# Gate search and weight splitting moved beside the experts of token block 0, and an FP4 network without loops

## The diff under test

In the experts' stage the gate stage disappears as a stage of its own. Its rounds, weight tiles and the first block's experts are put into one order, two steps of experts to a round. The gates are not known during block 0, so ScalarE copies block 0's expert outputs from PSUM to SBUF (`keep`, 8 copies), and VectorE weighs them during block 1, together with block 1's own; gate rows leave for DRAM and come back during block 1, and three quarters of the tokens' low parts are made there as well. The turn back at a block's end now stands behind the third step of the next block. All 8 blocks are written out without loops.

In the FP4 network the loops are written out, the tokens are read in place (the GpSimd copy `fp_xs` is gone), the first three blocks are expanded ahead instead of two, `silu` and `up` get two buffers, `hid` three, and GpSimd's last product of a block waits for the fourth quantizing operation of the block before.

```diff
                 @block.tensor
                 def _(pe):
+                    def total(n, width):
+                        pe.wait_ge(counted, n)
+                        pe.matmul(bank[T_BANK][:, 0:width], const[:, C_ONES:C_ONES + P], count[:, 0:width], start=True,
+                                  stop=True).then_inc(summed, 1)
+
+                    def weights(m):
+                        if m > 0:
+                            pe.wait_ge(w_split, m)
+                        for k, raw in enumerate(tile_of(m)[0]):
+                            last = pe.transpose(bank[G_BANK][:, k * P:(k + 1) * P], raw, ident)
+                        last.then_inc(w_full, 1)
...
+                    logits_of(pe, LNCH - 1).then_inc(l_full, 1)
+                    weights(0)
+                    weights(1)
+                    total(1, 1)
+                    weights(2)
+                    total(2, 3)
                     for n in range(LAG):
                         hidden(0, n)
-                    blocks(pe, phase)
+                    for i in range(1, NSTEP):
+                        if i + 2 < NW:
+                            weights(i + 2)
+                        step(0, 2 * i - 2)
+                        total(i + 2, 3)
+                        step(0, 2 * i - 1)
+                    total(NSTEP + 2, 1)
+                    for k in range(2 * NSTEP - 2, NCH):
+                        step(0, k)
+                        if k >= NCH - 2:
+                            gates_of(k - (NCH - 2))
+                    for tb in range(1, NI):
+                        for k in steps(tb):
+                            step(tb, k)
+                            if tb == 1 and k % 2 == 0 and k // 2 + 2 < NI:
+                                gates_of(k // 2 + 2)
+                            if tb == 2 and k == 1:
+                                turn(0)
+                            elif tb == 2 and k == 5:
+                                turn(1)
+                            elif tb > 2 and k == 2:
+                                turn(tb - 1)
+                    for n in range(NCH - LAG, NCH):
+                        down(NI - 1, n)
+                    turn(NI - 1)
...
                 @block.scalar
                 def _(act):
...
+                    def keep(e):
+                        act.wait_ge(h_used, (e + 1) * CH)
+                        act.activation(kept[:, e, :], bank[4 + e % 2][:, :], ACT.Identity).then_inc(y_kept, 1)
...
+                    for i in range(1, NSTEP):
+                        if i + 2 < NW:
+                            split(i + 2)
+                        step(0, 2 * i - 2)
+                        if i > 2 and i % 2 == 1:
+                            keep((i - 3) // 2)
+                        step(0, 2 * i - 1)
...
                 @block.vector
                 def _(dve):
...
+                    for i in range(1, NSTEP):
+                        if i > 1:
+                            candidates(3, uniti[:, :])
+                            units()
+                        low(*chunk(0, 2 * i - 2))
+                        decide(i)
+                        low(*chunk(0, 2 * i - 1))
...
+                    for tb in range(1, NI):
+                        for k in steps(tb):
+                            if tb == 1:
+
+                                if k >= 6 and k % 4 == 2:
+                                    combine(1, (k - 6) // 4)
+                                elif k >= 8 and k % 4 == 0:
+                                    combine(0, k // 4 - 2)
+                                elif k in (29, 31):
+                                    combine(0, (k - 17) // 2)
+                                elif k in (3, 5, 7):
+                                    low_parts((k - 1) // 2)
...
+                            low(*chunk(tb, k))
...
                 @block.gpsimd
                 def _(pool):
-                    def fetch(n, par):
...
-                        pool.tensor_copy(xs[:, par, :], xnT[:, at]).then_inc(x_ready, 1)
-
-                    def gate(n, par):
-
+                    def gate(n):
+
+
+
+                        if n == 2:
+                            pool.wait_ge(q_ready, 1)
+                        elif n > 2:
+                            pool.wait_ge(x_done, n - 2)
                         for k in range(4):
+                            if n > 0 and k == 3:
+                                pool.wait_ge(chain, (n - 1) * 7 + 4)
                             pool.wait_ge(gu_ready, n * 4 + (k + 1))
-                            pool.tensor_tensor(hid[:, par, k, :], silu[:, k, :], up[:, k, :], ALU.mult).then_inc(h_ready, 1)
...
+                            pool.tensor_tensor(hid[:, n % 3, k, :], silu[:, n % 2, k, :], up[:, n % 2, k, :],
+                                               ALU.mult).then_inc(h_ready, 1)
```

More of the change, by code:

```diff
@@ L780, in build @@
             xl = sbf("xl", [P, TOK], F32R)
-            gT = sbf("gT", [E, TOK])
+            GT = 4
+            gT = sbf("gT", [E, GT, 512])
             gates = nc.dram_tensor("gates", (E, TOK), F32, kind="Internal").ap()
-            g_out = sem("g_out")
+            g_out = [sem(f"g_out{k}") for k in range(3)]
             turned, stored = sem("turned"), sem("stored")
@@ L815, in build @@
             layernorm("ln2", lambda sp: None, tensor, lambda act: None, vector, follow=logits_of)
[L819 to L938, removed]
-                                v.step(dve.tensor_tensor(key[:, :], key[:, :], more[:, :], ALU.bitwise_or))
-                            v.leave(NSTEP // STEPS)
-                        v.step(dve.scalar_tensor_tensor(out=cand[:, 0:1], in0=one[:, :], scalar=key[:, 0:1],
-                                                        in1=flip[:, :], op0=ALU.bitwise_or, op1=ALU.bitwise_xor))
-                        dve.tensor_scalar(below[:, 0], logits[:, :], cand[:, 0:1].bitcast(F32), None, ALU.is_lt,
-                                          ALU.add, accum_out=count[:, 0:1]).then_inc(counted, 1)
-                        dve.wait_ge(summed, NSTEP + 2)
-                        v.step(dve.tensor_scalar(more[:, :], bank[1][:, 0:1], KTH - 0.5, 1.0, ALU.is_le, ALU.mult))
-                        v.step(dve.tensor_tensor(key[:, :], key[:, :], more[:, :], ALU.bitwise_or))
-                        v.step(dve.tensor_tensor(cand[:, 0:1], key[:, :], flip[:, :], ALU.bitwise_xor))
-                        dve.scalar_tensor_tensor(out=gate[:, :], in0=logits[:, :], scalar=cand[:, 0:1].bitcast(F32),
-                                                 in1=logits[:, :], op0=ALU.is_ge, op1=ALU.mult).then_inc(g_ready, 1)
-                        for c in range(LNCH):
-                            part = slice(c * LNT * P, (c + 1) * LNT * P)
-                            dve.wait_ge(xh_ready, c + 1)
-                            dve.tensor_tensor(xl[:, part], xnT[:, part], xh[:, part].bitcast(F32), ALU.subtract)
@@ new lines, in build @@
+            logits = sbf("logits", [P, NT * E])
+            below = sbf("below", [P, 3, NT * E])
+            gate = sbf("gate", [P, NT * E])
+            count = sbf("count", [P, 3])
+            unitf = sbf("unitf", [P, 3])
+            uniti = sbf("uniti", [P, 3], I32)
+            flip = sbf("flip", [P, 1], I32)
+            key = sbf("key", [P, 1], I32)
+            cand = sbf("cand", [P, 3], I32)
+            passed = sbf("passed", [P, 3])
+            times = sbf("times", [P, 1])
+            one = sbf("one", [P, 1], I32)
@@ L961, in build @@
             LAG = 3
+            NSTEP = 15
+            NW = NCH // 2
+            hid = sbf("hid", [P, 4, NB])
             hh = sbf("hh", [P, 4, NB], F32R)
             hl = sbf("hl", [P, 4, NB], F32R)
[L965 to L966 removed]
             GS = 4
[L968 to L973 removed]
@@ L974, in build @@
-            h_full, hid_ready, hh_ready, hl_ready, h_used, y_used, acc_done, a_full, x_added, chain = (
-                sem(n) for n in ("h_full hid_ready hh_ready hl_ready h_used y_used acc_done "
-                                 "a_full x_added chain").split())
-            gs_in = [sem(f"gs_in{k}") for k in range(GS)]
-            def chunks(tb, final):
-                for n in range(LAG, NCH + (0 if final else LAG)):
-                    yield (tb, n) if n < NCH else (tb + 1, n - NCH)
-            def blocks(engine, phase, *rest):
-                with engine.Fori(0, NI - 1) as tb:
-                    phase(tb, False, *rest)
-                phase(NI - 1, True, *rest)
+            spare = w1n[:, :, :].rearrange("p (n a) d -> p n (a d)", n=8)
@@ new lines, in build @@
+            gs, acc, gated = spare[:, 0:4, :], spare[:, 4:6, :], spare[:, 6:8, :]
+            kept = w2n
+            G_BANK, T_BANK = 6, 7
+            w_full, w_split, w_low, l_full, xh_ready, xl_ready, counted, summed, g_ready, gt_full, gt_stored, chain = (
+                sem(n) for n in "w_full w_split w_low l_full xh_ready xl_ready counted summed g_ready gt_full gt_stored "
```

(198 more changed lines are left out.)

223 lines of the change are left out of this document (121 added, 102 removed).

## The program it belongs to

```python
# layer 0: attention with residual, then a gated mixture of 8 experts
logits = einsum('bld,ed->ble', x, gate_weight)            # x: layer-normed, 4096 x 128
kth_val = sort(logits.reshape(-1))[4 * 128 * 6 - 1]       # the 3072nd smallest of 32768
gates = logits * (logits >= kth_val)
h = gelu(einsum('bld,ehd->bleh', x, w1) + b1)             # 8 experts, hidden width 512
y = einsum('bleh,edh->blde', h, w2) + b2.T
out = einsum('blde,ble->bld', y, gates)
# layer 1: delta-rule attention with residual, then a gated network in blockwise FP4
hid = silu(fp4(x) @ fp4(w_gate).T) * (fp4(x) @ fp4(w_up).T)   # width 352
out = fp4(hid) @ fp4(w_down).T
# fp4: per 16 values scale = max(|x|)/6, round to the FP4 grid, scale back
```

## Where the time went without the edit

| engine | busy us of the span | share |
|---|---|---|
| TensorE matmul (PE) | 1162.9 | 81% |
| VectorE (DVE) | 1102.1 | 77% |
| ScalarE (ACT) | 808.6 | 56% |
| GpSimd (POOL) | 129.8 | 9% |

### Profiler output for the unedited kernel

How to read it: one execution, slowest core, us unless ns; L and a number is a source line. 1 busy time by engine, 2 the same in 40 slices (tenths; PEclk the granted TensorE clock), 3 DMA queues, 4 the chain that set the end, 5 groups by cost and what they waited for, 6 DMA issues and landing times. The chain is left out here.

```text
span 1437.8 us, 21824 instructions
## 1 busy us (share of the span) xinstructions
PE 1162.9 (81%) x6939; PEld 865.5 (60%) x6939; DVE 1102.1 (77%) x3072; ACT 808.6 (56%) x1497; POOL 129.8 (9%) x269
## 2 busy tenths in 40 slices
PE   2888888888864799999999995969999887514686
PEld 2555555555453578777877773538777776412465
DVE  6576676767559676777777775869999999786996
ACT  3455555555453689888988886745444443013232
POOL 0111111111103100000000000000000000002562
PEclk9999999999965799999999997989999999856897
DMA  5000000000000211111111100000000000000000
GB/s 191 1 2 1 1 2 1 2 2 1 1 1 0 46 47 44 44 44 44 44 44 44 44 30 8 1 0 1 1 1 1 1 1 1 4 11 0 14 16 29
DMA packets 22034, 27.70 MB, mean 19 GB/s; under 512 B 1680, under 2 KB 11520, under 8 KB 21952
## 3 DMA queue, kind: packets, MB, share of 16 engines
q1 hardware_dynamic: 21952, 26.67, 6.3%
HBM read 24.44 MB, written 2.23 MB: 19 GB/s over the span
## 5 line engine op out<-in xcount | busy, mean ns | idle before, releaser
L1076 DVE TENSOR_TENSOR ffn_hl<-ffnw_w1n,ffn_hh 128x512 fp32r<-128x512 f32 x256 | 172.0, 690 | 95.8 <-ACT ffn_hh L1058 90.4
L607 ACT ACTIVATE att_prob<-bank 128x384 f32<-128x384 f32 x256 | 111.6, 488 | 145.4 <-PE bank L434 145.4
L1052 ACT ACTIVATE ffnw_w1n<-bank,ffn_b1T 128x512 f32<-128x512 f32 x256 | 176.6, 690 | 27.9 <-PE bank L1018 17.0
L1497 ACT ACTIVATE delta_kwq<-bank 128x512 f32<-128x512 f32 x192 | 107.2, 604 | 121.5 <-DVE delta_corr L1527 82.5
L684 DVE TENSOR_REDUCE att_mx<-bank 128x3 f32<-128x384 f32 x256 | 130.0, 551 | 56.6 <-PE bank L420 56.6
L1058 ACT ACTIVATE ffn_hh<-ffnw_w1n 128x512 fp32r<-128x512 f32 x256 | 162.1, 633 | 8.1
L1444 PE MATMUL bank<-delta_kq,delta_sel 128*128 128x256 f32 x512 | 116.2, 381 | 0.0
L1016 PE MATMUL bank<-ffn_xh,ffn_w1h 128*128 (+1 forms) x256 | 102.3, 400 | 2.2 <-DVE ffnw_w2n L1117 2.2
L1444 PEld LDWEIGHTS bank<-delta_kq,delta_sel 128*128 128x128 f32 x512 | 96.2, 190 | 12.5
L1017 PE MATMUL bank<-ffn_xh,ffn_w1l 128*128 (+1 forms) x256 | 102.0, 398 | 0.0
L1018 PE MATMUL bank<-ffn_xl,ffn_w1h 128*128 (+1 forms) x256 | 101.6, 397 | 0.0
(11 more groups left out here) (234 smaller groups left out, 2580.4 us busy)
## 6 DMA issues: line engine op xcount, KB each, us to landing
ffnw_w2n<-gates SPq DMA_DIRECT2D x64, 256.0 KB, 3.2
x<-in_L_attn_x SPq DMA_DIRECT2D x4, 512.0 KB, 6.4
ffnw_w2n<-in_L_ffn_w SPq DMA_DIRECT2D x1, 2048.0 KB
out_x<-x SPq DMA_DIRECT2D x8, 256.0 KB, 2.2
const<-in_const SPq DMA_DIRECT2D x1, 400.0 KB
fp_wdn<-in_L_ffn_w_down SPq DMA_DIRECT2D x1, 176.0 KB, 3.5
gates<-ffn_gT SPq DMA_DIRECT2D x8, 16.0 KB
fp_wgn<-in_L_ffn_w_gate SPq DMA_DIRECT2D x2, 64.0 KB, 1.9
```

Of the source, the lines that this page charges most:

```text
L607: act.activation(prob[:, g % 2, r, :], bank[A_BANK + r][:, 0:3 * P], ACT.Exp).then_inc(p_ready, 1)
L1052: act.activation(hid[:, n % 4, :], bank[n % 4][:, :], ACT.Gelu_apprx_tanh, bias=b1T[:, n:n + 1]).then_inc(hid_ready, 1)
L1076: dve.tensor_tensor(hl[:, n % 4, :], hid[:, n % 4, :], hh[:, n % 4, :].bitcast(F32), ALU.subtract).then_inc(hl_ready, 1)
L1497: act.activation(to[:, e:e + 2], bank[RING[m % EARLY]][:, :].rearrange("p (e m b) -> p e m b", e=2, b=B), ACT.Identity).then_inc(spread_in, 1)
```

## On the chip

The kernel now needs 3.3% less time.

The changed kernel takes 1396.35 us (median of 4 runs, 1393.15 to 1401.12) against 1443.65 before, a ratio of 0.967 with a 95% interval of 0.964 to 0.970. It is faster, by 47 us where 25 were forecast, and lies under the range. The profiled execution has a span of 1391.3 us against 1437.8. The traces of this document differ by some us already where all kernels are alike: the last logits begin between 416.62 and 425.18 us.

What follows compares the result with a forecast made beforehand. Block 0 was taken as bound by a loop through all engines, later experts by TensorE, the FP4 network by VectorE. Block 0 -15, block 1 +6, moved turn -10, FP4 -6 sum to -25 us: 1419 us, range 1403 to 1433.

Steps and rivals of the forecast that it cites:

- That block 0 would be bound by a chain through all engines: Block 0: candidates on VectorE, total and hidden matmuls on TensorE, GELU, high part, low part, then candidates again set its time.
- That a round would take 5.6 us: Block 0: a search round with two expert steps takes 5.6 us, against 3.4 alone; fourteen rounds make 78 us.
- The experts also start: Start of block 0: experts can start about 14 us after the logits, when three weight tiles are split.
- Block 0 was to end 15 us earlier: End of block 0: near 518 us of the span instead of about 533, 15 us won, not the full 66.
- the 66 us from the last logits to the first expert matmul: Gate stage before: 66 us with TensorE mostly idle, because 15 search rounds of 3.4 us stand in a row.
- That block 1 would be 6 us longer: Block 1: carrying 16 weighings, gate transposes and the low parts makes it about 6 us longer.
- That the moved turn gives about 10 us: Experts' blocks: the moved turn gives back some 1.5 us in each of seven blocks, about 10.
- That the FP4 network gains 6 us, for want of copies and loops: FP4 network, bound by VectorE: without 7.1 us of copies and without loops, 6 us less.
- The strongest way to slower: Block 0: gaps hold TensorE at its lower clock, rounds take 8 us, kernel ends at 1452 us; chance of slower 0.05.

## Looking back

### Why the prediction was wrong in its size

**The main cause.** The kernel went from 1443.65 to 1396.35 us because TensorE no longer stands idle through a gate stage of its own, because its turn at a block's end no longer waits, and because three of the FP4 network's four GpSimd products of a block stand beside operations that they hardly draw out. By the two traces the span is 46.5 us shorter: 34.4 between the first search candidates and the end of the experts, 13.6 in the FP4 stage, 0.3 ahead of the search, less 1.8 that the unchanged stage between them took longer in this execution. Of the 34.4, putting all search rounds ahead of block 0 again cost 14.9, so that much is the running beside each other; 11.2 goes with the separate stage, above all with the work between search and experts, which moved into block 1 and made it 3.1 longer; putting the turn back cost 8.9; the rest, 2.5, goes with the loops by subtraction alone. Of the 13.6, 10.0 lie between the first quantizing operation and the addition of the last block but one; the other 3.6, ahead of and behind it, were not tried.

The forecast of 25 us fell 21.5 short of the traces: 11.4 at the end of block 0, 7.6 in the FP4 stage, 2.9 in block 1 and 1.4 for the moved turn, less the 1.8 of the unchanged stage. Two steps failed: the length of a round, and what the FP4 network's gain is made of.

**That block 0 would be bound by a chain through all engines: right.** Candidates, total, hidden matmuls, GELU, high part, low part, candidates again: in the rows of one round each engine's wait ends with the link before it. Taking two counts of 0.40 us from the chain shortened the round from 4.88 to 4.08 us; taking ScalarE's copy of 0.58 us, which lies beside it, left it at 4.88 once GpSimd's product was kept out of the way.

**That a round would take 5.6 us: wrong, it takes 4.88.** This is the term of the sum that was mis-sized most. The estimate joined the old round of 3.4 us to a further run of activations. But the old round holds VectorE operations that are no link here: deciding (473.29 to 473.90 us of one round, between its total at 472.54 and its low part at 475.22) and the next units run while TensorE and ScalarE work on the hidden chunk. The trace before gives the large links (GELU 0.69, high part 0.63, low part 0.69, three counts of 0.40), 3.2 us in all; forming the candidates, the total, three hidden matmuls and the hand-overs make it 4.88. The 13 rounds from 436.54 to 500.24 us took 63.7 us, where 5.6 each would be 72.8: 9.1 us. The experts also start 9.3 us after the last logits begin (417.01 to 426.31), not 14, and the fill of the first round, some 5 us (426.31 to 436.54 is 10.2), was forgotten, which made up for the start. Block 0 was to end 15 us earlier and ended 26.4 earlier; 1.9 of these stand ahead of the change, since the last logits began at 417.01 and not at 418.92 us. The prediction also put the 66 us from the last logits to the first expert matmul down to the rounds; in the kernel before they take 49.0 of them (424.59 to 473.56), and 11.7 stand behind.

**That block 1 would be 6 us longer: half of it.** It takes 50.3 us against 47.2. TensorE is busy for 48.5 of them against 45.7 before, and these 2.8 us are nearly all that the block grew by. VectorE's added work (40.2 us busy against 33.9) found room beside it.

**That the moved turn gives about 10 us: right.** Blocks 2 to 7 are 11.4 us shorter; with the turn alone put back at a block's own end a block takes 46.7 us, in the changed kernel 44.9, with TensorE busy for all of them.

**That the FP4 network gains 6 us, for want of copies and loops: wrong in mechanism and size.** The stage got 13.6 us shorter. The prediction saw that VectorE's operations were drawn out while GpSimd works, and then counted GpSimd's work that disappears. What counted more is which operation GpSimd's work stands beside. From the first quantizing operation to the addition of the last block but one, the kernel before took 100.4 us and the changed one 90.4. With all four products of a block, instead of one, held back behind the fourth quantizing operation of the block before (its first `fp_qx`), still without copies and loops, it took 99.8. The copies drew out one operation of the kernel before, by 0.3 us; what they cost besides was not tried by itself. The page "SBUF — State Buffer" of the Trainium skill, in its section "Who interferes with whom", says that a VectorE operation with two inputs in SBUF contends with a GpSimd operation that reads SBUF, while a reduction never does. The trace agrees: the reduction stays at 1.61 us beside a product, `fp_qt` with two inputs takes 2.24 beside one and 1.63 in the last block, where none runs.

**The strongest way to slower came about for one short piece only.** It held that gaps in every round keep TensorE at its lower clock through block 0, and rounds of 8 us. The granted clock fell to the lower level once in the rounds, from 439.2 to 442.6 us, after TensorE had waited 2.69 us for a count; the round that began in this piece took 5.11 us instead of 4.88. In the rounds with one wait of 1.2 us the clock stayed at the upper level. The price was too high as well: at the lower level the expert matmuls began 0.43 us apart (426.88, 427.31, 427.73), where the prediction added up their recorded lengths of 0.56, which overlap.

### What to carry to other kernels

When two serial phases are run beside each other in one order, walk the chain that closes from one round to the next, link by link, with the durations of the old trace, and leave out what runs in a wait of it. Here the sum was the round, and a ScalarE copy of 0.58 us beside the chain cost nothing; but work beside the chain can still hold a link up by where it stands. Where VectorE binds and GpSimd helps, ask beside which VectorE operation each piece of GpSimd's work will stand: moving three products by a few us was worth 9.4 us here, where the copies that were deleted had drawn out one operation by 0.3 us.

### What was not expected of the hardware

Leaving out a ScalarE copy of 0.58 us a tile made the kernel 12.7 us slower (1409.08 us), mainly since GpSimd's product then began 0.16 us before a VectorE operation on three elements, which lasted 1.23 us instead of 0.21. With the product held back behind the counts the kernel took 1396.72 us. The profile shows such a delay as a longer operation, not as an idle engine.

In the FP4 network VectorE and GpSimd hold each other in turn. In the changed kernel the fourth product of a block begins 0.04 us behind a VectorE operation (1318.47 and 1318.43 us), and takes 1.64 us instead of the 0.93 of a product alone. When `fp_qt` begins at 1319.36, 0.75 us of this product are left; `fp_qt` ends 1.48 us behind the product's end and takes 2.24 us instead of 1.63. With all four products in that place each one but the first takes 2.3 us, each VectorE operation 2.23 or 2.24, and in all 21 operations that are drawn out 0.75 or 0.76 us of a product are left at the start. The page "SBUF — State Buffer" of the Trainium skill says under "Summary: rules for kernel authors" that, when a VectorE operation has two inputs in SBUF and a GpSimd operation reads SBUF, the second one to issue is blocked until the first finishes. The trace agrees in both places: the candidates ended 0.01 us behind a product of 1.37 us that had begun 0.16 us before them, and the 0.6 us by which `fp_qt` grows come from the rest of a product and not from a whole one.
